# The involution's products shared between VectorE and GpSimd, and the additions left to TensorE

## The diff under test

VectorE makes the products of columns 0 to 4, GpSimd those of columns 5 and 6, from a copy of their kernels that ScalarE takes out of PSUM (`KSB`). GpSimd keeps one addition of three blocks to three in columns 0 and 2. TensorE sums four blocks of columns 0 and 2, and all seven blocks of the other five columns. It takes the columns in the order 1, 5, 0, 3, 4, 6, 2, and each buffer's release goes by that order.

```diff
-FULL = (1, 3, 5)
+POOL_J = (5, 6)
+ADD_J = (0, 2)
+TAKE = (1, 5, 0, 3, 4, 6, 2)
+NDVE, NPOOL, NADD = K - len(POOL_J), len(POOL_J), len(ADD_J)
+KER_LEAD = 2 * NPOOL
...
+        KSB = sb("KSB", [IP, 2, NPOOL * KG])
...
-            def add_products(b):
+            def products(b):
+                def product(h0, s, j):
+                    pool.wait_ge(ker_copied, b * HR + h0 + 1)
+                    pool.wait_ge(xt_free, b * XPR + h0 + (K + 2))
+                    pool.wait_ge(prod_free, b * (HR * K) + h0 * K + TAKE.index(j) + 1)
+                    settle(pool)
+                    i = POOL_J.index(j)
+                    ker = KSB[:, s, i * KG:(i + 1) * KG]
+                    pool.tensor_tensor(PROD[j].rearrange("p (n c) -> p n c", c=C // G),
+                                       XPM[:, bass.ds(h0 * C, K * C)].rearrange("p (n c) -> p n c", c=C // G),
+                                       ker.rearrange("p (n a) -> p n a", a=1).broadcast_to([IP, KG, C // G]),
+                                       ALU.mult).then_inc(pool_ready, 1)
+                def add(h0, j):
+                    pool.wait_ge(prod_ready, b * (HR * NDVE) + h0 * NDVE + j + 1)
+                    pr = PROD[j]
+                    pool.tensor_tensor(pr[:, 3 * C:6 * C], pr[:, 0:3 * C], pr[:, 3 * C:6 * C], ALU.add)\
+                        .then_inc(pre_added, 1)
                 with pool.Fori(0, HR // 2) as i:
-                    for n in range(2 * K):
-                        ...
+                    for s in range(2):
+                        for j, a in zip(POOL_J, ADD_J):
+                            product(i * 2 + s, s, j)
+                            add(i * 2 + s, a)
...
+            def copy_kernels(n, s):
+                act.wait_ge(ker_ready, n * K + K)
+                act.wait_ge(pool_ready, n * NPOOL + NPOOL)
+                act.activation(KSB[:, s], PS[0:IP, 2 + 2 * s, KG:(1 + NPOOL) * KG], ACT.Copy).then_inc(ker_copied, 1)
...
             def accumulate(b, h0, s, j):
-                pe.wait_ge(pre_added, b * (HR * K) + h0 * K + j + 1)
+                if j in POOL_J:
+                    pe.wait_ge(pool_ready, b * (HR * NPOOL) + h0 * NPOOL + (POOL_J.index(j) + 1 + KER_LEAD))
+                elif j in ADD_J:
+                    pe.wait_ge(pre_added, b * (HR * NADD) + h0 * NADD + ADD_J.index(j) + 1)
+                else:
+                    pe.wait_ge(prod_ready, b * (HR * NDVE) + h0 * NDVE + j + 1)
                 pr = PROD[j]
-                left = K - 1 if j in FULL else K
-                for n in (3, 5):
-                    cols = (min(n + 2, left) - n) * C
+                first = 3 if j in ADD_J else 0
+                for n in range(first, K, 2):
+                    cols = (min(n + 2, K) - n) * C
                     last = pe.matmul(PS[0:IP, 5 + s, 0:cols], SH[0:IP, j:j + IP], pr[:, n * C:n * C + cols],
-                                     start=(j == 0 and n == 3), stop=(j == K - 1 and n == 5))
+                                     start=(j == TAKE[0] and n == first), stop=(j == TAKE[-1] and n + 2 >= K))
                 last.then_inc(prod_free, 1)
...
-                for j in range(K):
-                    accumulate(b, h0, s, j)
+                for j, take in enumerate(TAKE):
+                    accumulate(b, h0, s, take)
...
-                for j in range(K):
+                for j in range(NDVE):
                     ker = ker_at(s, j)
...
-                    dve.wait_ge(prod_free, b * (HR * K) + h0 * K + j + 1)
+                    if j == 4:
+                        dve.wait_ge(ker_copied, b * HR + h0 + 1)
+                    dve.wait_ge(prod_free, b * (HR * K) + h0 * K + TAKE.index(j) + 1)
```

More of the change, by code:

```diff
@@ L183, in build @@
                                                        sem("prod_free"))
-        half_added = sem("half_added")
+        ker_copied, pool_ready = sem("ker_copied"), sem("pool_ready")
         ohalf_ready, oe_ready, ot_ready, inv_done = (sem("ohalf_ready"), sem("oe_ready"), sem("ot_ready"),
@@ L313, in _ @@
                 pool.memset(tile[:], 0.0).then_inc(cleared, 1)
-            def add_products(b):
-                with pool.Fori(0, HR // 2) as i:
-                    for n in range(2 * K):
[L319 to L328, removed]
+            def products(b):
[15 more added lines that the diff above has]
+                        .then_inc(pre_added, 1)
+                with pool.Fori(0, HR // 2) as i:
+                    for s in range(2):
+                        for j, a in zip(POOL_J, ADD_J):
+                            product(i * 2 + s, s, j)
+                            add(i * 2 + s, a)
             def gather(b, which):
@@ L376, in _ @@
             with pool.Fori(0, B) as b:
-                add_products(b)
+                products(b)
                 gather(b, 0)
@@ L385, in _ @@
             act.sem_inc(xt_free, 2)
+            act.sem_inc(pool_ready, KER_LEAD)
             act.sem_inc(pix_ready, 2)
@@ L433, in involution @@
                 stage_pair(b, XP0, 1)
+                copy_kernels(b * HR, 0)
                 relus(b * (HR // 2) + 1)
+                copy_kernels(b * HR + 1, 1)
                 with act.Fori(0, HR // 2 - 2) as i:
@@ L438, in involution @@
                     stage_pair(b, i * 2 + XP0 + 1, 0)
+                    copy_kernels(b * HR + i * 2 + 2, 0)
                     half_out(b * HR + i * 2 + 1, 1)
@@ L441, in involution @@
                     stage_pair(b, i * 2 + XP0 + 2, 1)
+                    copy_kernels(b * HR + i * 2 + 3, 1)
                     relus(b * (HR // 2) + i + 2)
@@ L444, in involution @@
                 pixel_row(b, XPR - 1, XROW)
-                for h0 in range(HR - 3, HR):
-                    half_out(b * HR + h0, h0 % 2)
+                copy_kernels(b * HR + HR - 2, 0)
+                half_out(b * HR + HR - 3, 1)
+                copy_kernels(b * HR + HR - 1, 1)
+                half_out(b * HR + HR - 2, 0)
+                half_out(b * HR + HR - 1, 1)
             def pixels_out(b, which):
```

## What the kernel has to compute

```python
def _L0_conv_ref(x, ...):                  # G, K = 16, 7
    t = jnp.einsum('bchw,tc->bthw', x, reduce_w) + reduce_b[None, :, None, None]
    ...                                    # batch norm, PReLU
    ker = jnp.einsum('bthw,kt->bkhw', t, span_w) + span_b[None, :, None, None]
    ker = ker.reshape(b, G, K * K, h, w)   # an own 7x7 kernel for each pixel and group
    xp = jnp.pad(x, ((0, 0), (0, 0), (pad, pad), (pad, pad)))
    for idx in range(K * K):
        i, j = (idx // K, idx % K)
        patch = xp[:, :, i:i + h, j:j + w].reshape(b, G, c // G, h, w)
        out = out + patch * ker[:, :, idx][:, :, None]

x = x + _L0_conv_ref(_gn(x), ...)
```

## Where the time went without the edit

| | us |
|---|---|
| time before, median of 3 runs | 7551.53 (7496.17 to 7563.48) |
| the profiled execution, its own time | 7551.24 |
| its span in the profile | 7549.4 |
| busy over the span: TensorE / VectorE / GpSimd / ScalarE | 5453.4 / 5202.3 / 4486.9 / 1699.9 |

### Its profile

How to read it: one execution, slowest core, us unless ns; L and a number is a source line. 1 busy time by engine, 2 the same in 40 slices (tenths; PEclk the granted TensorE clock), 3 DMA queues, 4 the chain that set the end, 5 groups by cost and what they waited for, 6 DMA issues and landing times.

```text
span 7549.4 us, 85903 instructions
## 1 busy us (share of the span) xinstructions
PE 5453.4 (72%) x21504; PEld 3217.7 (43%) x21504; DVE 5202.3 (69%) x9321; ACT 1699.9 (23%) x3918; POOL 4486.9 (59%) x3815
## 2 busy tenths in 40 slices
PE   7985669555898566955689766685558986668556
PEld 4542337233554233833355433472235543347333
DVE  7985668555897556865589765685558975668555
ACT  1112330222111223022211122302221113330222
POOL 7965652555696555266579666425557966642554
PEclk9997889777999787978899887897779997889787
DMA  0029971999002998199900399729990029972999
GB/s 30 0 71 215 229 170 48 218 217 211 12 0 74 212 214 183 39 223 226 212 5 0 97 223 217 148 61 208 216 215 6 0 82 224 230 148 64 221 214 189
DMA packets 719789, 1052.38 MB, mean 139 GB/s; under 512 B 420625, under 2 KB 486387, under 8 KB 716584
## 3 DMA queue, kind: packets, MB, share of 16 engines
q0 software_dynamic: 645120, 943.02, 59.0%
q1 hardware_dynamic: 74536, 107.83, 4.8%
HBM read 984.60 MB, written 64.57 MB: 139 GB/s over the span
## 4 chain that ended last, share of the span: by engine, by line
DMA 27%; PE 26%; issue 18%; POOL 13%; DVE 9%; ACT 3%; SPq 2%; DVEq 1%; POOLq 0%; ACTq 0%
DMA ARENA<-sampling_scratch,IDXS 27%; PE PS L602 11%; POOL ARENA L348 8%; PE PS L774 8%; DVE AB L1055 6%; PE PS L590 3%; ACT AB L485 2%; SPq L273 2%; POOL DW L322 1%; POOL AB L322 1%; POOL ARENA L322 1%; PE PS L576 1%; DVEq L1055 1%; PE PS L587 1%; PE PS L744 1%
## 5 line engine op out<-in xcount | busy, mean ns | idle before, releaser
L1055 DVE SCALAR_TENSOR_TENSOR AB<-ARENA,W,AB 114x256 f32<-114x256 f32 x6048 | 2440.8, 479 | 1787.9 <-ACT AB L485 1750.0
L744 PE MATMUL PS<-AB,DW 128*128 128x448 f32 x4032 | 2205.8, 705 | 1513.7 <-ACT AB L493 1124.6
L348 POOL DMA_INDIRECT ARENA<-sampling_scratch,IDXS x2016 | 2497.7, 1239 | 936.9 <-POOL IDXS L344 475.3
L744 PEld LDWEIGHTS PS<-AB,DW 128*128 128x128 f32 x4032 | 953.5, 248 | 2476.2 <-ACT AB L493 1183.8
L485 ACT ACTIVATE AB<-ARENA,W 114x256 f32<-114x256 f32 x2016 | 858.7, 496 | 3092.0 <-DMA ARENA<-sampling_scratch,IDXS 3087.5
L344 POOL COPY IDXS<-IDX 114x4 int32 x504 | 95.8, 190 | 1229.6 <-DVE AB L1055 816.9
L733 PE MATMUL PS<-SH,AB 114*128 114x114 f32 x4032 | 506.7, 268 | 299.9 <-DVE AB L1055 299.7
L733 PEld LDWEIGHTS PS<-SH,AB 114*128 114x128 f32 x4032 | 442.8, 144 | 590.4 <-DVE AB L1055 453.2
L322 POOL TENSOR_TENSOR ARENA<-ARENA 118x768 f32<-118x768 f32 x224 | 406.8, 1838 | 224.7 <-DVE ARENA L919 222.4
L493 ACT ACTIVATE AB<-PS 128x448 f32<-128x448 f32 x1008 | 477.8, 523 | 37.7 <-PE PS L733 37.7
L322 POOL TENSOR_TENSOR AB<-AB 118x768 f32<-118x768 f32 x224 | 404.9, 1821 | 74.1 <-DVE AB L919 73.8
(11 more groups left out here) (109 smaller groups left out, 5430.8 us busy)
## 6 DMA issues: line engine op xcount, KB each, us to landing
sampling_scratch<-ARENA SPq DMA_DIRECT2D x224, 224.0 KB
ARENA<-sampling_scratch,IDXS POOLq DMA_INDIRECT x2016
DW<-in_dcn_wt SPq DMA_DIRECT2D x8, 2304.0 KB, 8.5
XC<-in_x SPq DMA_DIRECT2D x28, 448.0 KB
out<-XC SPq DMA_DIRECT2D x28, 448.0 KB
LW<-in_dyn_wt SPq DMA_DIRECT2D x4, 2304.0 KB, 13.5
SPW<-in_span_wt SPq DMA_DIRECT2D x1, 784.0 KB
OW<-in_off_wt SPq DMA_DIRECT2D x2, 288.0 KB
```

Of the source, the lines that this page charges most:

```text
L348: pool.indirect_dma_start(out=QUAD[r][t], out_offset=None, in_=quads, in_offset=bass.IndirectOffsetOnAxis(ap=IDXS[:, r, t:t + 1], axis=0), ...
L744: last = pe.matmul(PS[:, 6 + oh, 0:NPIX], DW[:, h, k * C + oh * P:k * C + (oh + 1) * P], SAMPT[k % RING][h], start=(k == 0 and h == 0), st ...
L1055: last = dve.scalar_tensor_tensor(out=SAMP[k % RING][t], in0=QUAD[k % RING][t][:, (c + 1) * C:(c + 2) * C], scalar=W4[:, c + 1, bass.ds(g ...
```

## Expected

The prediction took TensorE to bound the involution: 112 rows x 7.7 us = 860 us, and 7551 + 860 = about 8410 us. Its range, whose bounds the text doesn't give, was for edge rows and run scatter.

## Measured

Change in run time: +11.2%.

With the change the kernel takes 8395.29 us (median of 10 runs, 8335.15 to 8437.26), against 7536.07 us before (10 runs, 7496.17 to 7602.0). The ratio is 1.112 with a 95% interval of 1.107 to 1.117 (it is not the quotient of the medians, which is 1.114): slower by 859 us by the medians, and by 806 to 878 us by the interval. The profiled execution has a span of 8346.9 us.

The account below looks back on a forecast made before the run.

Parts of the forecast that it names:

- TensorE is the limit: In the involution, TensorE is busy for all 100 us read, VectorE and GpSimd 94 each; nothing outside paces it.
- both wait for about half of the time: In the involution after the change, VectorE and GpSimd were to wait for TensorE half of the time.
- a block of 256 columns costs 0.427 us: TensorE's involution sums: four blocks take 1.71 us, seven 2.99; a row's sums go from 10.7 to 18.4 us.
- the price goes by the column: TensorE's involution sums: time assumed proportional to columns, 1.71 us per 1024, three quarters of that for three blocks.
- the order of the columns, the copies on ScalarE and GpSimd's products cost little: In the involution, column order, ScalarE's copies and slower GpSimd products should cost little, as VectorE and GpSimd wait for TensorE.
- GpSimd's product would take about 4.0 us: In the involution, GpSimd's product of 1792 values needs about 4.0 us, giving GpSimd 11.7 us of work a row.
- The sum of 112 x 7.7 = 860 us: Over the involution's 112 rows, 7.7 us more each add 860 us; the other three layers don't change.
- what the prediction allowed for there: At the stage's edge rows TensorE waits for other things, so part of the addition hides; no size given.
- The strongest way to the other side: GpSimd's handing over of sums sets TensorE's spacing: row 12 us, about 7125 us; faster by over 1% had chance 0.02.

## Afterwards

### Why the prediction was right

The main cause is that the change puts 18 more blocks of 256 columns a row on TensorE, which was already busy in 100 of 100 us of this stage. With those blocks left out of the sum again, and all the rest of the change kept, the kernel took 7521.0 us against 7520.2 us of the kernel before; with those blocks summed by TensorE and the products all left on VectorE it took 8407.1 us.

- That TensorE is the limit, and not GpSimd, which stood at 94 of 100 us with it: right. The prediction argued it from the busy times and the spacing of two columns; the waits before the change show it more directly, as TensorE waited for GpSimd 1.0 us in 330. After the change GpSimd was busy for 41 of 100 us and VectorE for 48, so that both wait for about half of the time as forecast, and the row grew from 15.8 to 23.5 us. Their waits lead back to TensorE.
- That a block of 256 columns costs 0.427 us, and so a seven-block column 2.99 us and the change 7.7 us a row: right. Seven blocks took 3.00 us, four 1.72 us, three 1.29 us before the change, and the row grew by 7.7 us. With 9 instead of 18 additional blocks the row was 19.7 us and the kernel took 7972.3 us, for which the same price gives 7520 + 9 x 0.427 x 112 = 7950 us.
- That the price goes by the column was taken for granted in the prediction: summed over a row, a price by the matmul gives 0.76 us in both kernels. The columns of three and of four blocks before, 1.29 and 1.71 us for two matmuls each, already told the two apart. With 43 narrow matmuls in place of 24, on the same columns, the kernel took 8430.5 us; by the matmul it would have been about 10010.
- That the order of the columns, the copies on ScalarE and GpSimd's products cost little: right. With them and without the additional blocks the time didn't move (95% interval of the ratio 0.997 to 1.005).
- That GpSimd's product would take about 4.0 us: too long. It took 3.25 us. The 4.0 came from two lengths of addition, 1.82 us for 768 values and 0.73 us for 256, and was carried over to a product whose second operand is one value for 16. Why the product is cheaper by the value was not tried. Nothing hung on it, since GpSimd waits for most of the row.
- The sum of 112 x 7.7 = 860 us, and 8410 us: the medians lie 859 us apart, and the time was 8395.3 us. That is closer than the scatter can vouch for (806 to 878 us by the interval), so the agreement to a few us is luck. The traces bear the size out better: the stage grew by 212, 215, 214 and 211 us in the four images, 852 us of the 861 that 112 rows of 18 blocks at 0.427 us make. So some 10 us were hidden at the edges, a little of what the prediction allowed for there. In the last row of the first image, for one, TensorE waited 0.42, 0.23, 0.39 and 0.21 us for GpSimd's sums before the change, and had no such wait after.
- The strongest way to the other side, TensorE's spacing set by what GpSimd hands over and a row of 12 us: it didn't come. With GpSimd's work cut from 94 to 63 of 100 us and TensorE's columns left as they were, two rows took 31.61 us, against 31.62 us before.

One price can be held against the Trainium skill: the page "FP8 and Floating Point Precision", section "TensorE Precision Notes", says that true FP32 goes through the array in four passes. At the granted clock of 1.00, the 2.4 GHz level, four passes of 1024 columns would be 4 x 1024 / 2.4 GHz = 1.71 us, as an estimate from that page's four passes in which one column a cycle is assumed, and the trace agrees: 1.71 us before and 1.72 us after for four blocks.

### What to carry to other kernels

When three engines all stand above 90%, look which of them hardly ever waits for another. Here work moved off the other two was worth nothing, and work moved onto that one cost its full length in every row. A pre-addition that looks like overhead on GpSimd, 1.82 us, spared TensorE three float32 blocks, 1.28 us on the path; price what the receiving engine pays before taking such a step away. Two kernels with about the same columns per matmul can't tell a price by the column from a price by the matmul; compare columns of different width within one trace, or split the matmuls to see.

### What the runs showed of the hardware

VectorE's PReLU (128x448, both operands in SBUF) took 3.6 times as long beside GpSimd's product. The timeline of the changed kernel:

```profile
311.48 3.25 POOL L330 TENSOR_TENSOR DW<-ARENA,KSB 118x1792 f32<-118x1792 f32 x1 [13.39 <-ACT KSB L449]
...
312.73 2.48 DVE L937 SCALAR_TENSOR_TENSOR T<-AB,NA 128x448 f32<-128x448 f32 x1 [3.05 <-ACT AB L436]
...
314.69 2.19 POOL L338 TENSOR_TENSOR ARENA<-ARENA 118x768 f32<-118x768 f32 x1
```

and that of the kernel with all products on VectorE, where GpSimd stood idle at that moment:

```profile
311.70 0.69 DVE L900 SCALAR_TENSOR_TENSOR T<-AB,NA 128x448 f32<-128x448 f32 x1 [4.14 <-PE PS L586]
```

The PReLU is 2.48 us long instead of 0.69 and ends 0.48 us after the product does (315.21 and 314.73 us); the addition that GpSimd began at 314.69 us then took 2.19 us. In the next row, which has no PReLU, the same addition took 1.80 us:

```profile
337.56 1.80 POOL L338 TENSOR_TENSOR ARENA<-ARENA 118x768 f32<-118x768 f32 x1
```

VectorE's products, which read one operand from PSUM, kept their 2.01 us (2.02 us for the one begun at 318.48 us, beside GpSimd's product from 316.91 to 320.16 us). The Trainium skill's page "SBUF — State Buffer", section "SBUF: two separate sides", says that a VectorE instruction with two SBUF inputs and a GpSimd instruction that reads SBUF lock each other out for the whole instruction. The trace agrees in the main, in both directions, as each of the two was held while the other ran; not to the digit, since the PReLU ended 0.48 us after the product and needs 0.69 us alone. Here it cost nothing, as neither engine was the limit.

GpSimd's product took 3.25 us for 1792 values, 1.81 ns each, and its addition 1.82 us for 768, 2.37 ns each. Why the product is cheaper by the value wasn't tried.

Halving the width of TensorE's matmuls at equal columns cost next to nothing: 47.26 us for two rows instead of 47.07.
